# A first stage written out, with its work put in another order on three engines

**Profiler page.** The page is one execution under the profiler, slowest core; times in us unless marked ns, Lnnn a source line. Parts: engine busy times, 40 slices in busy tenths (PEclk is TensorE's granted clock), DMA queues, the critical chain, the costliest instruction groups (busy, mean ns, idle before and its releaser), DMA issues.

```text
span 2983.7 us, 53656 instructions
## 1 busy us (share of the span) xinstructions
PE 2466.1 (83%) x19142; PEld 1967.4 (66%) x19142; DVE 1945.7 (65%) x3852; ACT 1021.2 (34%) x1659; POOL 975.9 (33%) x1006
## 2 busy tenths in 40 slices
PE   7786777777779999999999975677777778777887
PEld 6675666666668888888777754555555555555554
DVE  8896999999963333332444445677777777777775
ACT  0004666666650000000111113445444444544444
POOL 1381000000000000000000017777777777777750
PEclk9999999999999999999999986799999999999998
DMA  3116555555568888888666644566666666666654
GB/s 83 9 23 154 222 224 223 215 216 214 215 238 300 300 299 292 301 300 301 234 240 246 234 163 130 163 199 197 207 202 201 194 203 205 200 200 209 200 180 120
DMA packets 215063, 615.69 MB, mean 206 GB/s; under 512 B 56445, under 2 KB 147287, under 8 KB 183601
## 3 DMA queue, kind: packets, MB, share of 16 engines
q1 hardware_dynamic: 161424, 432.82, 42.6%
q0 software_dynamic: 46480, 123.70, 13.6%
q10 hardware_dynamic: 7056, 57.81, 5.5%
HBM read 525.69 MB, written 89.38 MB: 206 GB/s over the span
## 4 chain that ended last, share of the span: by engine, by line
PE 51%; ACT 19%; DVE 13%; issue 8%; ACTq 3%; POOL 3%; DMA 3%; DVEq 1%; SPq 0%; POOLq 0%
PE acc L1654 23%; PE pair L1688 7%; ACT r_l L804 6%; DVE sc L1216 4%; PE acc L1606 4%; ACT r_zq L748 4%; PE pair L1705 3%; PE psA L1544 3%; ACT r_l L806 3%; POOL r_rows L672 3%; DVE r_rows L1214 2%; ACTq L731 2%; PE pair L1626 1%; PE psA L1677 1%; PE pair L1724 1%
## 5 line engine op out<-in xcount | busy, mean ns | idle before, releaser
L672 POOL DMA_INDIRECT r_rows<-kv_tab,idx_cur x882 | 835.4, 947 | 274.4 <-issue 272.6
L1654 PE MATMUL acc<-r_zq,r_rows 128*128 128x256 f16 x7203 | 820.3, 273 | 7.0 <-DVE r_zq L1042 3.7
L1654 PEld LDWEIGHTS acc<-r_zq,r_rows 128*128 128x128 bf16 x7203 | 711.1, 99 | 104.7 <-issue 10.8
L658 POOL DMA_DIRECT2D kv_tab<-store x49 | 26.5, 542 | 1508.8 <-DVE store L1164 1445.4
L1688 PE MATMUL pair<-r_zq,r_l 128*128 128x128 f32 x1764 | 239.7, 291 | 158.8 <-DVE r_rows L1214 88.2
L1705 PE MATMUL pair<-r_oh,r_w 128*128 128x512 bf16 (+1 forms) x1716 | 363.6, 367 | 0.0
L748 ACT CAST r_zq<-pair 128x784 bf16<-128x784 f32 x392 | 305.6, 836 | 165.3 <-PE pair L1626 164.7
L1688 PEld LDWEIGHTS pair<-r_zq,r_l 128*128 128x128 f32 x1764 | 216.9, 198 | 192.2 <-DVE r_rows L1214 108.3
L1762 PE MATMUL acc<-r_rows,r_oh 128*128 128x136 f32 x1764 | 227.3, 290 | 87.2 <-DVE r_rows L1228 87.2
L1762 PEld LDWEIGHTS acc<-r_rows,r_oh 128*128 128x128 f32 x1764 | 218.9, 198 | 108.7 <-issue 108.7
L1626 PE MATMUL pair<-r_rows 128*128 128x196 bf16 x1568 | 188.8, 252 | 105.8 <-ACT r_zq L748 62.6
(11 more groups left out here) (222 smaller groups left out, 3136.9 us busy)
## 6 DMA issues: line engine op xcount, KB each, us to landing
r_rows<-adj SPq DMA_DIRECT2D x147, 1568.0 KB, 7.1
adj<-r_zq SPq DMA_DIRECT2D x49, 1568.0 KB, 5.3
r_oh<-adj SPq DMA_DIRECT2D x132, 512.0 KB, 4.4
r_rows<-in_edge_attr ACTq DMA_DIRECT2D x49, 1152.0 KB, 5.7
r_tab<-drow_tab SPq DMA_DIRECT2D x49, 576.0 KB, 4.3
r_rows<-kv_tab,idx_cur POOLq DMA_INDIRECT x882, 3.1
r_rows<-adj SPq DMA_DIRECT2D x12, 640.0 KB, 4.7
kv_tab<-store POOLq DMA_DIRECT2D x49, 128.0 KB, 6.1
```

The lines of the kernel that those rows point to most:

```text
L672: pool.indirect_dma_start(rows[:, w.mod(2), k * D2:(k + 1) * D2], None, kv_tab, bass.IndirectOffsetOnAxis(ap=idx_cur[:, w.mod(2), k:k + 1] ...
L1654: m = mm(acc[:, G.mod(2), 0:width], aslot[:, G.mod(3), s, :], z[:, s, :], start=(s == 0), stop=(s == NW - 1))
```

**Timings so far.**

| what | value |
|---|---|
| time, median of 3 | 2981.99 us |
| the profiled execution: its own time, its span | 2985.34 us, 2983.7 us |
| mean granted clock of TensorE | 0.977 |
| stretch 500 to 650 us, in the first stage: TensorE, VectorE, ScalarE busy | 117.72, 137.19, 101.97 of 150 us |
| granted clock there | 1.00 |
| mean of one copy of `xs` (L785), `sT` (L764), `ST` (L765) in the first stage | 327, 335, 345 ns |
| share of the chain of waits from 600 to 640 us: copies of counts L748, feature matmuls L1606 | 21.2%, 18.6% |
| 400 to 800 us: longest wait of VectorE, and its next (32 windows) | 12.0 us, 11.3 us |
| 400 to 800 us: ScalarE's count copies L748 waiting for TensorE | 97.1 us |

**Computes.**

```python
edge_index = jnp.stack([src, dst])
# layer 0: mean of edge features per destination, then a two-layer perceptron with a norm inside
summed = segment_sum(edge_attr, dst);  agg = summed / max(cnt, 1)
h = concat([x, agg]) @ W1 + b1
h = layernorm(h) * gamma + beta;  h = where(h >= 0, h, a * h)
x = layernorm(x + h @ W2 + b2)
# layer 1: three steps of normalised propagation;  layer 2: attention over edges, 8 heads
# layer 3: edge_agg = segment_sum(edge_attr @ We + be, dst); x_comb = concat([x, edge_agg])
#          h = x_comb + segment_sum(x_comb[src], dst);  relu(h @ W1 + b1) @ W2 + b2
```

**Modification.** First stage, slot (w, e, f):

- VectorE: the hidden transpose's combination comes after the edge one-hots; the last quarter's one-hots come before the last small steps.
- TensorE: the output product of f moves from block 8 to block 16; the last 7 feature matmuls move from behind block 31 to block 24, ahead of the last quarter; all three transposes (two of e, one of w) follow them there.
- ScalarE: `xs` is copied at the fourth block group instead of the sixth; the copy `sT` is gone, and the product reads `ST`; the first window's edge rows are loaded before the table copies.
- The loop over 44 slots is written out on all engines. In the attention stage the copy `sT` is gone as well.

```diff
@@ skewed_twice
-    with eng.Fori(0, (NW - 5) // 2) as i:
-        for h in range(2):
-            body(W(i, h + 4, 2), W(i, h + 3, 2), W(i, h + 2, 2))
-    body(W(0, NW - 1, 0), W(0, NW - 2, 0), W(0, NW - 3, 0))
+    for v in range(4, NW):
+        body(W(0, v, 0), W(0, v - 1, 0), W(0, v - 2, 0))
@@ ScalarE, ahead of the stage
+            act.wait_ge(s_first, 3)
+            load_edges(W(0, 0, 0))
+            copy_tables(0)
...
             def usual_case():
-                load_edges(W(0, 0, 0))
@@ ScalarE, l0
                     if summed:
                         act.wait_ge(s_edge, e.v + 1 + CREDIT)
-                        copy(sT[:, :], acc[:, e.mod(2), 0:P]).then_inc(s_tc, 1)
                         copy(at_window(ST, e), acc[:, e.mod(2), 0:P]).then_inc(s_tc, 1)
...
+                    if w is not None and q == 4:
+                        copy(xs[:, :], at_window(X, w)).then_inc(s_xs, 1)
...
                     if e is not None and q == 6:
-                        hidden_halves(e)
+                        hidden_halves(e, 3 if w is None else 4)
                     if w is not None:
-                        if q == 6:
-                            copy(xs[:, :], at_window(X, w)).then_inc(s_xs, 1)
                         count_blocks(w, q)
@@ ScalarE, l2_end
                 act.wait_ge(s_tp, TP2 + w.v + 1)
+                if not root:
+                    copy(xT[:, :], psA[:, 0:P]).then_inc(s_tc, 1)
+                    return
+                copy(sT[:, :], at_window(ST, w)).then_inc(s_spare, 1)
                 copy(xT[:, :], psA[:, 0:P]).then_inc(s_tc, 1)
-                copy(sT[:, :], at_window(ST, w)).then_inc(s_tc, 1)
@@ VectorE, l0
-                if f is not None:
-                    transposed_hidden(f)
                 batch(lo_onehots, 1)
                 batch(comb_onehots, 1)
                 if w is not None:
                     dve.wait_ge(s_edge, w.v + 1)
                     onehot(w, iota_f[:, :]).then_inc(s_oh0, 1)
+                if f is not None:
+                    transposed_hidden(f)
+                batch(lo_onehots, 2)
+                step(hid)
+                batch(comb_onehots, 2)
                 step(ends)
                 step(hid)
                 step(ends)
-                step(hid)
-                batch(lo_onehots, 2)
+                batch(lo_onehots, 3)
                 step(ends)
                 step(hid)
-                batch(comb_onehots, 2)
+                batch(comb_onehots, 3)
                 step(ends)
-                batch(lo_onehots, 3)
                 step(hid)
                 step(ends)
                 step(hid)
                 step(ends)
                 step(ends)
-                batch(comb_onehots, 3)
@@ TensorE, l0
-                    if f is not None and b == QB:
+                    if f is not None and b == 2 * QB:
                         l0_out(f)
-                    if e is not None and b == 3 * QB:
-                        l0_turn(e, None)
-                    if w is not None and b == WB // 2:
+                    if w is not None and b == 2 * QB:
                         pe.wait_ge(s_oh0, w.v + 1)
                         pe.wait_ge(s_ea[w.mod(2)], (w.div(2) + 1) * 16)
                         l0_features(w, 0, KM)
+                    if b == 3 * QB:
+                        if w is not None:
+                            l0_features(w, KM, K)
+                        l0_turn(e, w)
...
-                l0_features(w, KM, K)
-                if e is not None:
-                    pe.wait_ge(s_half, e.v * 4 + 4)
-                l0_turn(None, w)
```

More of the change, by code:

```diff
@@ L473, in build @@
         N_CONST = 12
-        TP1, TC1, MM1, VAR1, H1 = 3 * NW, 3 * NW, NW, 2 * NW, NW
-        TP2, TC2, MM2, VAR2, H2 = 5 * NW, 5 * NW, 3 * NW, 3 * NW, 3 * NW
-        TP3, TC3, MM3, VAR3, H3 = 6 * NW, 7 * NW, 4 * NW, 4 * NW, 4 * NW
+        TP1, TC1, MM1, VAR1, H1 = 3 * NW, 2 * NW, NW, 2 * NW, NW
+        TP2, TC2, MM2, VAR2, H2 = 5 * NW, 4 * NW, 3 * NW, 3 * NW, 3 * NW
+        TP3, TC3, MM3, VAR3, H3 = 6 * NW, 5 * NW, 4 * NW, 4 * NW, 4 * NW
         def at_window(t, w):
@@ L599, in any_case @@
                 sp.wait_ge(g_tab, 1)
+                sp.wait_ge(s_ea[0], 16)
                 rounds(sp, load_round)
@@ L718, in _ @@
             nc.scalar.activation(clip[:, :, :], clip[:, :, :], ACT.Sqrt).then_inc(s_sqrt, 1)
[L719 to L727, removed]
             def load_edges(w):
@@ L734, in load_edges, with copy_tables @@
                               ).then_inc(s_ea[w.mod(2)], 16)
+            def copy_tables(half):
+                for n, (table, a, b) in enumerate(TABLE_COPIES):
+                    act.wait_ge(s_ct, half * 4 + n + 1)
+                    at = (half * HALF + a) * CB
+                    copy((comb_t, lo_t)[table][:, at:at + (b - a) * CB], (psA if n % 2 == 0 else acc[:, 0, :])[:, 0:(b - a) * CB]).then_inc(s_ctc, 1)
+            act.wait_ge(s_first, 3)
+            load_edges(W(0, 0, 0))
+            copy_tables(0)
+            act.wait_ge(s_fold, 1)
+            copy(l3_m[:, :], psA[:, 0:D]).then_inc(s_foldc, 1)
+            copy(l3_v[:, :], psA[:, D:2 * D]).then_inc(s_foldc, 1)
             def hidden_std(n):
@@ L748, in count_blocks, with hidden_halves @@
                 copy(v, c.rearrange("p b (w n) -> p b w n", n=BN)).then_inc(s_evac, 1)
-            def hidden_halves(e):
-                act.wait_ge(s_tp, e.v * 3 + 3)
+            def hidden_halves(e, turned):
+                act.wait_ge(s_tp, e.v * 3 + turned)
                 act.wait_ge(s_hT, e.v + 1)
@@ L767, in l0 @@
                         copy(sT[:, :], at_window(ST, e)).then_inc(s_tc, 1)
-                        act.sem_inc(s_tc, 1)
                 if w is not None:
@@ L1591, in l0_turn @@
                     pe.wait_ge(s_h, h.v + 1)
+                    pe.wait_ge(s_hT, h.v + 1)
                     turn(psB[:, 0:P], hbuf[:, 0:P], ident[:, :]).then_inc(s_tp, 1)
@@ L1608, in l0_features, with l0 @@
                     m.then_inc(s_edge, 1)
-            def l0(w, e, f, tables=None):
+            def l0(w, e, f, tables=None, general=False):
                 for b in range(WB):
-                    if f is not None and b == QB:
+                    if f is not None and b == 2 * QB:
                         l0_out(f)
-                    if e is not None and b == 3 * QB:
-                        l0_turn(e, None)
-                    if w is not None and b == WB // 2:
+                    if w is not None and b == 2 * QB:
                         pe.wait_ge(s_oh0, w.v + 1)
@@ L1630, in l0 @@
                     if e is not None and b == 3:
-                        pe.wait_ge(s_tc, e.v * 3 + 3)
+                        pe.wait_ge(s_tc, e.v * 2 + 2)
                         mm(psA[:, D2:2 * D2], xT[:, :], w1a, start=True, stop=False)
                         mm(psA[:, D2:2 * D2], ones3[:, :], bias3[:, 0:D2], start=False, stop=True)
-                        mm(psA[:, 0:D2], sT[:, :], w1b, start=True, stop=True).then_inc(s_mm, 1)
+                        mm(psA[:, 0:D2], sT[:, :] if general else ST[:, e.v, :], w1b, start=True, stop=True).then_inc(s_mm, 1)
                 if tables is not None:
                     tables()
-                if w is None:
-                    return
-                l0_features(w, KM, K)
-                if e is not None:
-                    pe.wait_ge(s_half, e.v * 4 + 4)
-                l0_turn(None, w)
             def propagate(phase, z, width, pieces):
@@ L1767, in l2 @@
                 if e is not None:
-                    l2_end(e, e)
+                    l2_end(e, e, general=False)
                 if c is not None:
@@ L1771, in l2, with l2_end @@
                         sum_piece(c, g)
-            def l2_end(w, G):
+            def l2_end(w, G, general=True):
                 pe.wait_ge(s_h, H2 + w.v + 1)
                 turn(psA[:, 0:P], xs[:, :], ident[:, :]).then_inc(s_tp, 1)
-                pe.wait_ge(s_tc, TC2 + w.v * 2 + 2)
+                pe.wait_ge(s_tc, TC2 + w.v + 1)
                 mm(psB[:, 0:D], xT[:, :], l3_w1a[:, :], start=True, stop=False)
-                mm(psB[:, 0:D], sT[:, :], l3_m[:, :], start=False, stop=True).then_inc(s_mm, 1)
+                mm(psB[:, 0:D], sT[:, :] if general else ST[:, w.v, :], l3_m[:, :], start=False, stop=True).then_inc(s_mm, 1)
             def l3_turn(e):
@@ L1794, in usual_case @@
                 l0(W(0, 3, 0), W(0, 2, 0), W(0, 1, 0))
[L1795 to L1798, removed]
+                for v in range(4, NW):
+                    l0(W(0, v, 0), W(0, v - 1, 0), W(0, v - 2, 0))
                 l0(None, W(0, NW - 1, 0), W(0, NW - 2, 0))
@@ L1849, in l0_window @@
                     l0_turn(None, w)
-                    l0(None, w, None)
+                    l0(None, w, None, general=True)
                     l0_out(w)
```

**Outcome.** The edit cost 3.4% of the run time.

The changed kernel takes 3082.7 us, the median of four runs (3077.3 to 3085.91), against 2981.52 us before: the ratio is 1.0337, with a 95% interval of 1.0319 to 1.0355. The change makes the kernel about 101 us slower.

What follows compares the result with a forecast made beforehand. The prediction took a ScalarE-TensorE chain of waits to bound the first stage, not VectorE: +1.1 us in 47 slots, +51 us, less 11 us (first window) and 9 us (attention), sum +31 us, 3013 us, range 2988 to 3034 us.

Steps and rivals of the forecast that it cites:

- its sum: Whole kernel: +51 us in the first stage, -11 us first window, -9 us attention stage; +31 us, 3013 us.
- What bounds a slot: First stage: the chain of waits runs from ScalarE to TensorE and back, never resting on VectorE; one slot lasts 12.76 us.
- Features into the chain: First-stage slot: last seven feature matmuls now precede the transposes; halves begin 2.85 us after block 16, not 2.08, +0.8 us.
- Output product into the chain: First-stage slot: the 0.81 us output product, formerly run during ScalarE's edge-row load, is unhidden behind block 15, +0.8 us.
- Copies and register work out of the chain: First-stage slot: copies xs and sT, some 0.17 us each, and about 0.2 us of edge-load register work go, -0.5 us.
- net +1.1 us per slot: First stage: features and output product moved in, copies and register work out; +1.1 us in 47 slots, +51 us.
- First window and attention: Early edge load ends the first window's 11.75 us wait, -11 us; attention product waits for one copy fewer, -9 us.
- The clock: First stage: the prediction has no term for TensorE's clock.
- Written-out loop: First stage: the prediction has no term for writing out the loop.

**Why the prediction was right in its direction and wrong in its size.**

The change makes the kernel slower because its new order puts TensorE's work into the one chain that sets a slot, and because the time in which TensorE then stands idle lets its clock fall, which costs more than the longer slots themselves (65.7 us against 47.7 us over the 43 steady slots). The prediction gave 3013 us, 2988 to 3034; measured were 3082.7 us. The step that failed is its sum: it priced the new slot at the full clock. With small unused matmuls put into TensorE's idle time, and the changed kernel otherwise as it was, the time was 3016.98 us: the clock is 66 of the 70 us by which the forecast was too low. Without the 65.7 us that slots took above their full-clock length, the profiled execution would be 28.2 us longer than before, where the forecast's sum had 31 us.

- **What bounds a slot: right.** The forecast said that the chain of waits runs between ScalarE and TensorE and never rests on VectorE, though VectorE was busy 137.19 us of 150. After, VectorE had the better order and was busy only 112.20 us of 150: it waited for the others. It finished the normalised hidden rows at 602.77 us, and TensorE asked for them at 604.18.
- **Features into the chain: right.** The last seven feature matmuls were to delay ScalarE's work on the halves of the hidden rows from 2.08 to 2.85 us behind block 16, +0.8 us per slot; the halves began 2.92 us behind it. With these matmuls alone put back (and the transpose of x with them) they began 2.07 us behind it, and the full-clock slot fell from 13.86 to 13.01 us.
- **Output product into the chain: right.** Behind block 15 nothing was to hide the output product, +0.8 us; it takes 0.80 us there, and with it alone put back (and VectorE's step that feeds it) the full-clock slot fell to 12.9 to 13.1 us.
- **Copies and register work out of the chain: right where tried.** Forecast were -0.5 us per slot, for the copies `xs` and `sT` and for register work around the load of the edge rows. With the old order, the loop written out and the copies `sT` left out a slot took 12.44 us in place of 12.75: -0.31 us. The 0.2 us of register work had no row behind it; from the hidden product's copy to the next count copy ScalarE took 1.45 us before and 1.28 us in that run. The rest was to come from moving the copy `xs`, which was not tried by itself. The net +1.1 us per slot came out as 13.86 - 12.75 = 1.11 us at the full clock.
- **First window and attention: right, a little small.** The early load of the first edge rows was to save 11 us, and one copy less ahead of the attention stage's product 9 us. The first output product came 12.8 us earlier; the attention stage, from its first such product to its last, took 1066.2 us in place of 1076.4, and all that follows the first stage took 12.3 us less.
- **The clock: missed.** The slot before had TensorE busy 9.98 of 12.76 us at a granted clock of 1.00; the new slot at full clock has it busy 9.87 of 13.84 us, with waits of 1.60, 0.52 and 1.85 us in a row. The prediction took the granted clock of 1.00 in the stage before as given, although it forecast a slot with the same work and more waiting. After the change 22 of 43 steady slots took over 16 us, and the mean of the 43 was 15.39 us; what they took above 13.86 us adds up to 65.7 us. In such a slot the granted clock was 0.70, and its 11 feature matmuls took 4.44 us at a granted clock of 0.55, where they take 2.56 us at 1.00.
- **Written-out loop: no cost that shows.** The prediction gave it none, and with the old order put back and all else of the change kept, the written-out loop among it, the kernel took 2945.27 us, 36 us less than the kernel before.

On the clock the Trainium skill, "TensorE: Matmul & The Clock Gate", Part 1, says that the array has two clocks, 1.2 and 2.4 GHz, and that the lower one is the default which activity releases. The trace agrees in kind: at a granted clock of 0.55, near the lower level, the feature matmuls took 1.73 times as long as at 1.00 (4.44 / 2.56 us), and with 24 more matmuls per slot and nothing else changed the granted clock from 350 to 800 us rose from between 0.86 and 0.88 to 0.98.

What stays open: the rest of VectorE's new order and the place of `xs` were not tried with the old order on TensorE, so whether they would shorten the slot of 12.44 us is not known. What exactly in the waits makes the clock fall, their sum or the longest of them, was not tried either. What is on record: from 400 to 800 us TensorE's longest wait was 1.3 us before (granted clock 1.00), 1.4 us with the old order put back (1.00) and 1.5 us with the unused matmuls (0.98), but 1.6 us with the output product put back (0.85 to 0.92) and 2.2 us both with the features put back (0.91 to 0.92) and in the changed kernel (0.86 to 0.88). These kernels differ in more than that, so the order of these figures is no proof.

**What to carry to other kernels.**

Before work is moved, find the chain that closes on itself once per iteration and see what runs beside it: work that ran in the shadow of a wait costs its full length when it is moved in front of what the wait is for (here 0.85 and 0.8 us for two moves of TensorE). When an iteration gets longer with the same TensorE work in it, price the clock as well: look at the granted clock of the stretch and at TensorE's waits, and keep slots at the lower level within the range. And a change of several parts is worth taking apart: the parts outside the order were worth 36 us, the order lost 137 us (3082.7 - 2945.27).

**What the runs showed of the hardware that was not expected.**

- TensorE's clock went up and down within a stage of steady work. The changed kernel has slots of 13.86 us at a granted clock of 1.00 next to slots of 16.8 us, though every slot does the same; no wait of TensorE in the full-clock slot was longer than 1.85 us, and none from 400 to 800 us longer than 2.2 us.
- Two orders that keep TensorE busy for nearly the same part of a slot had different clocks. With the features alone put back, TensorE was busy 10.12 us of a full-clock slot of 13.02 us, close to the 9.98 of 12.76 us of before, and yet in that single run the granted clock of the stage was 0.91 to 0.92 where it had been 1.00.
- Unused matmuls paid: 24 of them per slot, 1.66 us of TensorE's time, gave back 66 us.
